# A graph layer and a routed feed-forward layer on one core: twelve feed-forward turns on rows picked by a safe threshold, with the exact search for the selected rows inside those turns

## The chip, the cores and the metric

One NeuronCore of a Trainium2 chip runs one launch. The metric is the device time in microseconds (us) of that launch; the time before is the median of three runs. The engines are TensorE (PE), VectorE (DVE), ScalarE (ACT), GpSimd (POOL) and SyncE (SP, which here only issues DMAs). Each engine works off its own instructions in order and waits on semaphores for the others.

## What is computed

There are 50000 rows of 256 numbers and 50000 edges, sorted by target. First two graph layers, then a feed-forward layer for about half of the rows:

```python
src, tgt = (edge_index[0], edge_index[1])
h = jax.nn.relu(_sage_conv(x, src, tgt, W1_l, b1, W1_r))
return _sage_conv(h, src, tgt, W2_l, b2, W2_r)
...
weights = (jnp.einsum('bsd,do->bso', x, wr) + br)[..., 0]
k = max(1, int(CAPACITY * s))
kk = k - 1 if k > 1 else 1
_, idx = jax.lax.top_k(weights, k)
sel_idx = idx[:, :kk]
sel = jnp.take_along_axis(x, sel_idx[:, :, None], axis=1)
h = jax.nn.gelu(jnp.einsum('bkd,dh->bkh', sel, w1) + b1)
y = jnp.einsum('bkh,hd->bkd', h, w2) + b2
...
y = y * w_sel[..., None]
processed = jnp.zeros_like(x).at[batch_idx, sel_idx].set(y)
return processed + x
```

`_sage_conv` is the mean over a row's neighbours times one matrix, plus a bias, plus the row times another. Both layers work on the layer norm of `x` and add their result to it. So 24999 rows, those with the largest router weight, get the feed-forward network (256 to 1024 to 256 columns); the others pass through. Which rows these are is known only when all 50000 weights are.

## The kernel before

Rows are handled in 100 groups of 500 (`NG`, `GN`), a group being 4 tiles of 125 rows. Row number 125 c + p belongs to lane (partition) p and column c, so that `stat` [125, 400, 4] holds for each row its mean, its reciprocal deviation and its weight.

**Phase A** (first graph layer) and **phase B** (second layer and router) each run 100 group turns. In phase B, for group g, PE transposes the rows (L1348) and forms the neighbour sums (L1355) into four PSUM banks (`inputs_b`), ACT copies them out as float32r high parts (L1130), DVE subtracts these from the banks to get low parts (`low_parts`, L680), and PE multiplies by the matrices in three products each (`dense`, L1363 and L1341 to L1343). PE's order is `inputs_b(g+1)`, then `outputs_b(g)`, and `inputs_b(g+1)` may write the banks only when the low parts of g are done. DVE's order in `turn_b(g)` is: two low parts, `x1_b(g-2)` (adds the dense result to the row and takes statistics, L854 to L864), two low parts, `router_b(g-2)` (weight of the row, L887 to L900). ACT writes the base of the output (row plus its layer norm), SP stores it, and POOL gathers the neighbours' rows of later groups by indirect DMAs (L395).

**The search.** When phase B is done, DVE has all weights. It turns them into ordered integers, splits these into two halves of 16 bits (L940 to L945), and finds the threshold in 16 rounds of base 4: in each, three compare-and-count instructions over [125, 400] (L961), a PE matmul with ones that sums the lanes (L1464), and small steps that pick the digit (L967 to L973). After 8 rounds the low halves are recoded (L977 to L982). Then ties at the threshold are ranked (L984 to L997), places in each lane are counted (L999 to L1003), and `next_eight` (L1007 to L1013) takes from each lane the next eight selected rows into `n_tab` and `q_tab`. SP has stored `stat` to `row_stats` meanwhile.

**Phase C**, the feed-forward turns, takes 500 rows a turn, four from each lane. POOL fetches a turn's rows (`fetch_selected`: two copies, four indirect DMAs for `sb_SG` from `row_stats` and four for `sb_X` from `result`, all L395) and stores a turn's results (`store_selected`, L478). In its list `pair(i)` is: fetch 2i+3, store 2i, fetch 2i+4, store 2i+1; the first twelve pairs also write four DMAs of left-over rows each (`list_over`, L485). DVE normalises (`norm_c`, L1037 and L1041), PE transposes (L1348), ACT and DVE make high and low parts (L1283, L1047), PE forms eight hidden blocks of 128 columns (L1497 to L1499, six matmuls each), ACT applies Gelu into `sb_GL` (L1290), DVE splits it into high (a cast, L1054) and low parts (L1056), PE multiplies by the second matrix (96 matmuls, L1341 to L1343), and DVE adds the result to the base (`result_c`, L1066). The hidden blocks use four banks, so block h waits for the Gelu of block h-4; the second product waits at its first tile for the low part of each block. There are 47 main turns and four for lanes with more than 188 selected rows.

## Time and profile before

| | |
|---|---|
| median of three runs | 3206.8 us (3205.83 to 3208.56) |
| profiled execution: time, span | 3205.87 us, 3204.2 us |
| PE, DVE, ACT, POOL busy | 94%, 79%, 53%, 64% of the span |
| TensorE clock, mean granted | 0.976 |
| ends of the phases on PE | A at 944.6, B at 1885.3, C at the end |
| feed-forward turns | 51 (408 Gelu instructions, eight a turn) |

Busy times overlap, and the share of a whole span mixes three phases with different limits. Whether an engine sets the pace is read from a stretch of one phase, and from which wait ends last there.

### The profile page before, as it was taken

How to read it: one execution, taken by the hardware profiler on the slowest of the kernel's cores; microseconds unless marked ns; L12 is line 12 of the kernel's file. 1: busy time of each engine (PE TensorE's matmuls, PEld its weight loads, DVE VectorE, ACT ScalarE, POOL GpSimd, SP SyncE). 2: the span in 40 equal slices, each digit the busy share in tenths (PEclk: the TensorE clock that was granted, in tenths of full speed). 3: DMA queues.
4: the chain of work that ended last, by engine and by line, in shares of the span. 5: the costliest groups of instructions: out<-in, count | busy, mean ns of one | idle time of the engine just before them, and what ended most of it. 6: DMA issues, size and time to landing. Idle time of an engine off the chain costs nothing.

```text
span 3204.2 us, 77214 instructions
## 1 busy us (share of the span) xinstructions
PE 3012.7 (94%) x23432; PEld 2906.5 (91%) x23433; DVE 2525.3 (79%) x8100; ACT 1706.8 (53%) x3520; POOL 2064.1 (64%) x2341
## 2 busy tenths in 40 slices
PE   2999999999989999999999952999999999999998
PEld 2999999999989999999999951999999889999997
DVE  7988888888858999999999986777777667676765
ACT  2988888888866666666666630323222222232322
POOL 5666666666636656655655612788887778787873
PEclk9999999999999999999999975999999999999999
DMA  5777777777757888888888840222222212222210
GB/s 137 189 193 191 195 193 196 193 192 191 195 162 206 241 236 234 242 235 234 240 239 234 240 122 11 40 47 41 40 46 43 43 40 52 49 45 50 48 42 22
DMA packets 471373, 447.77 MB, mean 140 GB/s; under 512 B 172083, under 2 KB 426520, under 8 KB 471314
## 3 DMA queue, kind: packets, MB, share of 16 engines
q1 hardware_dynamic: 341314, 259.25, 28.9%
q0 software_dynamic: 127600, 184.74, 24.6%
...
q14 instruction: 40, 0.33, 0.0%
...
## 4 chain that ended last, share of the span: by engine, by line
PE 77%; POOL 11%; issue 8%; DVE 3%; DMA 1%; ACT 0%; POOLq 0%; SPq 0%; DVEq 0%; ACTq 0%
PE ps L1343 15%; PE ps L1341 15%; PE ps L1342 15%; PE ps L1355 14%; PE ps L1348 6%; POOL sb_X L395 4%; PE ps L1498 3%; PE ps L1497 3%; PE ps L1499 3%; POOL sb_SG L395 2%; POOL result L478 2%; POOL rest_rows L485 2%; PE ps L1363 2%; DVE sb_G L961 1%; POOL sb_G L395 1%
## 5 line engine op out<-in xcount | busy, mean ns | idle before, releaser
L680 DVE TENSOR_TENSOR sb_U<-ps,sb_U 128x500 fp32r<-128x500 f32 x800 | 501.6, 669 | 203.1 <-ACT sb_U L1130 202.4
L395 POOL DMA_INDIRECT sb_G<-hidden,sb_idx x500 | 518.0, 1036 | 216.3 <-issue 175.6
L395 POOL DMA_INDIRECT sb_G<-in_x,sb_idx x500 | 521.1, 1042 | 175.6 <-issue 175.6
L1130 ACT ACTIVATE sb_U<-ps 128x500 fp32r<-128x500 f32 x800 | 437.1, 587 | 271.5 <-PE ps L1355 204.3
L1355 PE MATMUL ps<-sb_S,sb_G 128*128 128x100 f32 x4000 | 481.0, 276 | 31.0 <-ACT sb_G L1149 22.3
L1290 ACT ACTIVATE sb_GL<-ps,sb_fb_col 128x500 f32<-128x500 f32 x408 | 276.8, 678 | 427.0 <-PE ps L1499 401.2
L1355 PEld LDWEIGHTS ps<-sb_S,sb_G 128*128 128x128 f32 x4000 | 468.7, 194 | 32.3 <-issue 14.4
L1341 PE MATMUL ps<-sb_f_hi,sb_U 128*125 128x256 f32 x1632 | 463.0, 284 | 0.7 <-DVE sb_U L1056 0.7
L1342 PE MATMUL ps<-sb_f_lo,sb_U 128*125 128x256 f32 x1632 | 459.4, 282 | 0.0
L1343 PE MATMUL ps<-sb_f_hi,sb_U 128*125 128x256 f32 x1632 | 458.7, 281 | 0.0
L1283 ACT ACTIVATE sb_CTH<-ps 128x500 fp32r<-128x500 f32 x102 | 54.6, 585 | 529.1 <-PE ps L1348 529.1
L395 POOL DMA_INDIRECT sb_SG<-row_stats,sb_iq x204 | 279.4, 1370 | 76.1 <-issue 75.5
L395 POOL DMA_INDIRECT sb_X<-result,sb_ig x204 | 287.2, 1408 | 62.2 <-issue 62.2
L1497 PE MATMUL ps<-sb_CTH,sb_f_hi 128*128 128x500 f32 x816 | 317.4, 389 | 6.0 <-DVE sb_CTL L1047 6.0
L1498 PE MATMUL ps<-sb_CTL,sb_f_hi 128*128 128x500 f32 x816 | 318.8, 391 | 0.0
L1499 PE MATMUL ps<-sb_CTH,sb_f_lo 128*128 128x500 f32 x816 | 317.5, 389 | 0.0
L1341 PEld LDWEIGHTS ps<-sb_f_hi,sb_U 128*125 128x125 f32 x1632 | 304.3, 186 | 4.0 <-DVE sb_U L1056 1.8
L1342 PEld LDWEIGHTS ps<-sb_f_lo,sb_U 128*125 128x125 f32 x1632 | 303.9, 186 | 2.0
L1343 PEld LDWEIGHTS ps<-sb_f_hi,sb_U 128*125 128x125 f32 x1632 | 303.9, 186 | 0.0
L478 POOL DMA_INDIRECT result<-sb_G,sb_isc x204 | 250.6, 1228 | 73.7 <-issue 73.1
L1056 DVE TENSOR_TENSOR sb_U<-sb_GL,sb_U 128x500 fp32r<-128x500 f32 x408 | 281.3, 689 | 14.0
L1348 PE MATMUL ps<-sb_ident,sb_X 125*128 125x125 f32 x2008 | 258.0, 271 | 32.5 <-DVE sb_O L1041 27.3
...
## 6 DMA issues: line engine op xcount, KB each, us to landing
...
hidden<-sb_O SPq DMA_DIRECT2D x100, 448.0 KB
sb_X<-hidden SPq DMA_DIRECT2D x100, 448.0 KB
result<-sb_O SPq DMA_DIRECT2D x100, 448.0 KB
...
sb_edge_tab<-edge_records SPq DMA_DIRECT2D x500, 2.0 KB
sb_G<-in_x,sb_idx POOLq DMA_INDIRECT x500
sb_G<-hidden,sb_idx POOLq DMA_INDIRECT x500
```

Of the source, the lines that this page charges most:

```text
L395: gp.indirect_dma_start(out=out_t[:, j], out_offset=None, in_=table, in_offset=bass.IndirectOffsetOnAxis(ap=offsets[:, j:j + 1], axis=0), ...
L478: gp.indirect_dma_start(out=out, out_offset=bass.IndirectOffsetOnAxis(ap=isc[:, s, k:k + 1], axis=0), in_=YO[:, s, k, :], in_offset=None, ...
L680: v.tensor_tensor(lo[:, s, d, :], banks[bank][:, 0:GN], hi[:, s, d, :].bitcast(fp32), ALU.subtract).then_inc(e["lo"], 1)
L1130: s_.activation((XTH if own else ATH)[:, s, d, :], banks[bank][:, 0:GN], ACT.Copy).then_inc(e["hi"], 1)
L1341: t.matmul(o, lh, rh, start=first, stop=False)
L1342: t.matmul(o, lh, rl, start=False, stop=False)
L1343: return t.matmul(o, ll, rh, start=False, stop=last)
L1348: last = t.transpose(banks[d][:, R * k:R * k + R], rows[0:R, k, P * d:P * d + P], ident[0:R, 0:R])
L1355: last = t.matmul(banks[KD + d][:, NE * j:NE * j + NE], edges[:, j, P * d:P * d + P], S[:, s, j, :], start=True, stop=True)
L1497: t.matmul(o, f1_hi[:, d, at], CTH[:, d, :], start=(d == 0), stop=False)
L1498: t.matmul(o, f1_hi[:, d, at], CTL[:, d, :], start=False, stop=False)
L1499: last = t.matmul(o, f1_lo[:, d, at], CTH[:, d, :], start=False, stop=(d == KD - 1))
```

## The change

The core of the diff (lines that only rename or move are left out):

```diff
+    HEAD_OCTS, HEAD_GROUPS = 6, NG - 8
+    HEAD, HEAD_COLS = HEAD_OCTS * OCT, HEAD_GROUPS * TN
+    AFTER_HEAD = MAIN - HEAD
...
-        BG, X2, YO, BB = X[0:R], XN[0:R], G[0:R, :, 0:TN, :], O
+        BG, X2, YO, BB = sb("HB", [R, 2, TN, D]), XN[0:R], G[0:R, :, 0:TN, :], X[0:R]
+        head_key, sure = stage[0:R, 1280:1280 + NC], stage[0:R, 1280 + NC:1280 + NC + HEAD_COLS]
...
+            sp.wait_ge(b["tab"], HEAD_GROUPS)
+            for s in range(2):
+                sp.wait_ge(b[f"st{s}"], 32 * (HEAD_GROUPS // 2))
+            sp.wait_ge(c["stat_out"], 16)
+            store_stats(0, HEAD_COLS, c["stat_out"])
...
+            HEAD_PAIRS = HEAD_OCTS - 1
+            pool.wait_ge(c["stat_out"], 32)
+            for n in range(3):
+                fetch_selected(n, n % 2, n // 2 + 1, n < 2, head=True)
+            for i in range(HEAD_PAIRS - 1):
+                pair(i, 2, i > 0)
+            pool.wait_ge(c["stat_out"], 48)
+            pair(HEAD_PAIRS - 1, 1)
             pool.wait_ge(q["rest_out"], 16)
             for i in range(2 * OVER_OCTS):
...
+                if spread:
+                    last = v.bn_stats(ST[0:R, s, TN, :], stat[:, 0:HEAD_COLS, 2])
...
+            def head_total():
+                dve.wait_ge(c["total"], 1)
+                after(v.tensor_scalar(head_thr[:, :], banks[7][0:R, 0:1], 1.0 / R, None, ALU.mult), c["tied"])
+                v.scalar_tensor_tensor(key_v, w_head, head_thr[:, 0:1], bad_head, ALU.is_ge, ALU.max,
+                                       accum_out=lane_cnt[:, :]).then_inc(c["counted"], 1)
+
...
+            def head_rows():
+                dve.wait_ge(c["total"], 2)
...
+                after(v.scalar_tensor_tensor(sure_v, w_head, head_thr[:, 0:1], bad_head, ALU.is_ge, ALU.is_gt), cs)
+                after(v.tensor_tensor(head_key[:, 0:HEAD_COLS], sure, col_rank[:, 0:HEAD_COLS], ALU.mult), cs)
+                next_eight(0, head_key)
...
+            turn_b(NG - 5, 1, NG // 2 - 3, False, between=head_total)
+            turn_b(NG - 4, 0, NG // 2 - 2, False, between=head_rows)
+            turn_b(NG - 3, 1, NG // 2 - 2, False)
+            next_eight(1, head_key)
+            turn_b(NG - 2, 0, NG // 2 - 1, False, True)
+            next_eight(2, head_key)
+            low_parts(NG - 1, 1, b, range(2 * KD))
+            x1_b(NG - 3, 1, NG // 2 - 2)
+            router_b(NG - 3, 1, False)
...
+            def open_round(r):
+                m = r % 2
+                for j in range(3):
+                    last = v.tensor_scalar(dummy[j], hi if r < DIGITS else lo, trial[:, j:j + 1], 0.0, ALU.is_ge, ALU.add,
+                                           accum_out=lane_cnt3[:, j:j + 1])
+                last.then_inc(c["counted"], 1)
+                v.tensor_scalar(steps[1 - m][:, :], steps[m][:, :], 0.25, None, ALU.mult)
+
...
+            def close_round(r):
+                m = r % 2
+                dve.wait_ge(c["total"], ASKED + r + 1)
+                v.tensor_scalar(reach[:, :], banks[ask_bank(r)][0:R, 0:3], float(KSEL), 0.0, ALU.is_ge, ALU.add,
...
-            def hidden_c(n, first):
-                for h in range(KH):
+            def hidden_c(n, blocks=range(KH)):
+                for h in blocks:
                     dve.wait_ge(c["gelu"], KH * n + h + 1)
-                    if not first and h == 0:
-                        dve.wait_ge(c["m2b"], n)
-                    v.tensor_copy(HTH[:, h, :], GL[:, h % 2, :]).then_inc(c["hhi"], 1)
-                    dve.wait_ge(c["hhi"], KH * n + h + 1)
                     v.tensor_tensor(HTL[:, h, :], GL[:, h % 2, :], HTH[:, h, :].bitcast(fp32), ALU.subtract).then_inc(c["hlo"], 1)
...
+            def between(n, place):
+
+                at = 3 * (n - 1) + place - 2
+                if at == -1:
+                    ordered_bits()
+                if 1 <= at <= 2 * DIGITS:
+                    close_round(at - 1)
+                    if at == DIGITS:
+                        low_level()
+                if 0 <= at < 2 * DIGITS:
...
+            def turn_c(n, s, turn, first=False, last=False, search=False):
+                hidden_c(n, range(2))
+                if search:
+                    between(n, 1)
+                hidden_c(n, range(2, KH))
+                if search:
+                    between(n, 2)
                 if not last:
...
+            norm_c(0, 0, 0, True)
+            low_c(0)
+            x1_b(NG - 2, 0, NG // 2 - 1)
+            hidden_c(0, range(2))
+            router_b(NG - 2, 0, False)
+            x1_b(NG - 1, 1, NG // 2 - 1)
+            hidden_c(0, range(2, 4))
+            router_b(NG - 1, 1, False)
+            hidden_c(0, range(4, 6))
+            add_c(0, 0, True)
+            hidden_c(0, range(6, KH))
+            norm_c(1, 1, 0, True)
+            add_c(1, 1, True)
...
-                    s_.activation(GL[:, h % 2, :], banks[2 + h % 4][:, 0:GN], ACT.Gelu_apprx_tanh,
+                    if not first and h == 0:
+                        act.wait_ge(c["m2b"], n)
+                    s_.activation(GL[:, h % 2, :], banks[2 + h % 4][:, 0:GN], ACT.Gelu_apprx_tanh, bias=fb1_col[:, h:h + 1])
+                    s_.activation(HTH[:, h, :], banks[2 + h % 4][:, 0:GN], ACT.Gelu_apprx_tanh,
                                   bias=fb1_col[:, h:h + 1]).then_inc(c["gelu"], 1)
...
+            hidden_c(0, True, range(2))
+            sqrt_b(NG - 2, 0)
+            hidden_c(0, True, range(2, 4))
+            rows_b(NG - 2, 0, NG // 2 - 1, False)
+            sqrt_b(NG - 1, 1)
+            hidden_c(0, True, range(4, 6))
+            rows_b(NG - 1, 1, NG // 2 - 1, False)
...
+            def ask(bank, count, columns):
+
+                pe.wait_ge(c["counted"], count)
+                t.matmul(banks[bank][0:R, 0:columns.shape[1]], ones[0:R, 0:R], columns, start=True, stop=True).then_inc(c["total"], 1)
...
+                def between(place):
+                    at = 3 * (n - 1) + place - 2
+                    if place == 3 and at <= 3 * 8:
+                        pe.wait_ge(c["y"], 2 * n + 1)
+                    if 0 <= at < 2 * DIGITS:
+                        ask(ASK_BANK[place], ASKED + at + 1, lane_cnt3[:, :])
...
-            for level in range(2):
-                with pe.Fori(0, DIGITS) as i:
-                    pe.wait_ge(c["counted"], i + (DIGITS * level + 1))
-                    t.matmul(banks[0][0:R, 0:3], ones[0:R, 0:R], lane_cnt3[:, :], start=True, stop=True).then_inc(c["total"], 1)
...
```

In words. **Early rows.** From the rows of groups 0 to 91 (46000 of them) a threshold is taken: each lane's mean of the weights plus 0.75 deviations, averaged over the lanes by PE (`ask`, a matmul with ones in a bank that `dense` has not yet reached). `head_total` counts the rows over it; `head_rows` checks that even with all 4000 later rows above them they would be within the 24999, and then marks them (`sure`). Each lane's first 48 such rows fill six octets, that is twelve turns. These steps stand inside the DVE turns of groups 94 to 98. SP stores the statistics of the first 368 columns as soon as group 94's base is stored, POOL fetches from it after its last gather, and PE goes from the last `dense` into turn 0.

**Turn 0** contains on DVE and ACT the statistics and bases of the last two groups. **Turns 1 to 6** hold the 16 search rounds, three places a turn: after the second hidden block, after the eighth, and after `norm_c` and `add_c`. At each DVE closes the last round and opens the next. PE sums the counts after its sixth hidden block, after its second and after its fourth tile. Ties and places are worked out in turns 7 and 8, the number of turns in turn 9. The rows already taken are left out of the places, so that 35 main turns and the left-over ones follow.

**In every turn** ACT computes Gelu twice, into `sb_GL` and straight into the high part, in place of DVE's cast; the gathered rows lie in a buffer of their own (`sb_HB`); `norm_c` and `add_c` signal apart. In phase B a reciprocal of four columns per group replaces one of 400 columns.

**Where it shows in the order of instructions.** First DVE at group 96, before (a group's turn in phase B from its second pair of low parts on; `sb_U` holds high and low parts):

```order
L680 TENSOR_TENSOR sb_U<-ps,sb_U 128x500 x2
L887 RECIPROCAL sb_RR<-sb_RT 125x4
L889 TENSOR_SCALAR sb_RP<-sb_RR 125x4
L890 SCALAR_TENSOR_TENSOR sb_NMR<-sb_MV,sb_RR 125x4
L870 SCALAR_TENSOR_TENSOR sb_G,sb_wdot<-sb_X,sb_MV,sb_wr_row 125x256 x4
```

The same place now (`sb_stage` holds the marks and the keys of the early rows, `sb_m` the eight largest):

```order
L714 TENSOR_TENSOR sb_U<-ps,sb_U 128x500 x2
L996 TENSOR_SCALAR sb_need<-ps 125x1
L998 TENSOR_TENSOR sb_head_thr<-sb_head_thr,sb_need 125x1
L999 MEMSET sb_stage 125x32
L1000 SCALAR_TENSOR_TENSOR sb_stage<-sb_stat,sb_head_thr,sb_bad 125x368
L1001 TENSOR_TENSOR sb_stage<-sb_stage,sb_col_rank 125x368
L974 MAX sb_m<-sb_stage 125x8
L976 TENSOR_SCALAR sb_m8far<-sb_m 125x8
L977 MATCH_REPLACE sb_stage<-sb_m,sb_stage 125x400
L979 TENSOR_SCALAR sb_n_tab<-sb_m,sb_lane 125x8
L980 SCALAR_TENSOR_TENSOR sb_q_tab<-sb_m8far,sb_lane,sb_m 125x8
L927 RECIPROCAL sb_RR<-sb_RT 125x4
```

The marks and the first octet stand between the low parts of group 96 and the router of group 94.

Second ACT at the start of the feed-forward turns, before:

```order
L1283 ACTIVATE sb_CTH<-ps 128x500 x2
L1290 ACT_TABLE_LOAD
L1290 ACTIVATE sb_GL<-ps,sb_fb_col 128x500 x8
L1283 ACTIVATE sb_CTH<-ps 128x500 x2
L1290 ACTIVATE sb_GL<-ps,sb_fb_col 128x500 x8
```

Now, from the second hidden block of turn 0 on (L1446 and L1447 are the two Gelus, L1390 the square root for the last groups, L1397 their base):

```order
L1446 ACTIVATE sb_GL<-ps,sb_fb_col 128x500
L1447 ACTIVATE sb_U<-ps,sb_fb_col 128x500
L1390 ACT_TABLE_LOAD
L1390 ACTIVATE sb_RT<-sb_MV,sb_eps_col 125x4
L1446 ACT_TABLE_LOAD
L1446 ACTIVATE sb_GL<-ps,sb_fb_col 128x500
L1447 ACTIVATE sb_U<-ps,sb_fb_col 128x500
L1446 ACTIVATE sb_GL<-ps,sb_fb_col 128x500
L1447 ACTIVATE sb_U<-ps,sb_fb_col 128x500
L1397 ACTIVATE sb_O<-sb_X,sb_NMR,sb_RP 125x256 x4
L1390 ACT_TABLE_LOAD
```

Two square roots of phase B stand among the Gelus, and each brings two table loads.

Third DVE in a feed-forward turn, before (eight pairs of cast and low part run without a break, then `norm_c`):

```order
L1054 CAST sb_U<-sb_GL 128x500
L1056 TENSOR_TENSOR sb_U<-sb_GL,sb_U 128x500
L1054 CAST sb_U<-sb_GL 128x500
L1056 TENSOR_TENSOR sb_U<-sb_GL,sb_U 128x500
L1037 TENSOR_SCALAR sb_X<-sb_X,sb_SG 125x256 x4
```

Now, in turn 2 (`sb_O` holds the halves of the weights, `sb_edge_tab` is scratch):

```order
L1161 TENSOR_TENSOR sb_U<-sb_GL,sb_U 128x500 x2
L1058 TENSOR_SCALAR sb_reach,sb_digit<-ps 125x3
L1061 SCALAR_TENSOR_TENSOR sb_found<-sb_digit,sb_steps,sb_found 125x1
L1064 TENSOR_SCALAR sb_trial<-sb_steps,sb_found 125x3
L1050 TENSOR_SCALAR sb_edge_tab,sb_lane_cnt<-sb_O,sb_trial 125x400 x3
L1053 TENSOR_SCALAR sb_steps<-sb_steps 125x3
L1161 TENSOR_TENSOR sb_U<-sb_GL,sb_U 128x500 x6
```

The casts are gone, and a whole search round stands after the second low part.

## Rows read from the trace of the kernel before

**Rows 1.** Timeline of PE: start us, length, engine, line, operation, count [idle before].

```profile
1884.97 0.28 PE L1343 MATMUL ps<-sb_w2l_hi,sb_U 128*125 128x256 f32 x1
...
1999.39 0.78 PE L1497 MATMUL ps<-sb_CTH,sb_f_hi 128*128 128x500 f32 x1 [1.39 <-DVE sb_CTL L1047]
...
2024.73 0.39 PE L1497 MATMUL ps<-sb_CTH,sb_f_hi 128*128 128x500 f32 x1
...
2915.74 0.39 PE L1497 MATMUL ps<-sb_CTH,sb_f_hi 128*128 128x500 f32 x1
...
3169.11 0.39 PE L1497 MATMUL ps<-sb_CTH,sb_f_hi 128*128 128x500 f32 x1
```

**Rows 2.** Timeline of DVE, one search round; in brackets the idle time before.

```profile
1905.17 0.63 DVE L961 TENSOR_SCALAR_CACHE_REDUCE sb_G<-sb_X,sb_trial 125x400 f32<-125x400 f32 x1 [0.24 <-DVE sb_trial L956]
...
1907.58 0.16 DVE L967 TENSOR_SCALAR_CACHE_REDUCE sb_reach<-ps 125x3 f32<-125x3 f32 x1 [0.59 <-PE ps L1464]
...
1908.30 0.63 DVE L961 TENSOR_SCALAR_CACHE_REDUCE sb_G<-sb_X,sb_trial 125x400 f32<-125x400 f32 x1
```

**Rows 3.** The chain of waits, the last fetch before turn 0.

```profile
1988.26 4.29 DMA sb_X<-result,sb_ig
```

**Rows 4.** Timeline of POOL: starts of fetches 0, 1, 12, 14, 30 and 32.

```profile
1975.94 0.18 POOL L466 COPY sb_ig<-sb_n_tab 125x4 uint32<-125x4 uint32 x1 [113.76 <-DVE sb_q_tab L1013]
...
1989.54 0.20 POOL L466 COPY sb_ig<-sb_n_tab 125x4 uint32<-125x4 uint32 x1
...
2240.05 0.29 POOL L466 COPY sb_ig<-sb_n_tab 125x4 uint32<-125x4 uint32 x1
...
2288.98 0.28 POOL L466 COPY sb_ig<-sb_n_tab 125x4 uint32<-125x4 uint32 x1
...
2677.18 0.49 POOL L466 COPY sb_ig<-sb_n_tab 125x4 uint32 x1
...
2719.38 0.29 POOL L466 COPY sb_ig<-sb_n_tab 125x4 uint32 x1
```

**Rows 5.** Timeline of phase B's end, PE and DVE, groups 98 and 99.

```profile
1860.49 1.02 PE L1348 MATMUL ps<-sb_ident,sb_X 125*128 125x125 f32 x8
1861.73 1.26 DVE L680 TENSOR_TENSOR sb_U<-ps,sb_U 128x500 fp32r<-128x500 f32 x2 [0.63 <-ACT sb_U L1130]
...
1865.97 1.23 DVE L680 TENSOR_TENSOR sb_U<-ps,sb_U 128x500 fp32r<-128x500 f32 x2
...
1869.73 0.70 PE L1348 MATMUL ps<-sb_ident,sb_X 125*128 125x125 f32 x5
...
1872.74 0.36 PE L1363 MATMUL ps<-sb_bias_r,sb_ones_r 128*125 128x256 f32 x1
```

**Rows 6.** Groups of instructions, two turns from 2862 on: busy, mean ns, idle before.

```profile
L1054 DVE CAST sb_U<-sb_GL 128x500 fp32r<-128x500 f32 x16 | 7.2, 449 | 3.5 <-ACT sb_GL L1290 3.0 <-DVE sb_q_tab L1013 0.2
...
L1066 DVE SCALAR_TENSOR_TENSOR sb_G<-ps,sb_w_sel,sb_O 125x256 f32<-125x256 f32 x8 | 3.5, 479 | 4.2 <-PE ps L1343 4.2
...
L1047 DVE TENSOR_TENSOR sb_CTL<-ps,sb_CTH 128x500 fp32r<-128x500 f32 x4 | 2.5, 673 | 6.1 <-ACT sb_CTH L1283 6.1
```

**Rows 7.** Windows, the same two turns: busy us of PE, PEld, DVE, ACT, POOL.

```profile
2862.00:2908.06 46.06, 46.06 (x307) 42.39 (x306) 31.54 (x69) 12.99 (x20) 36.76 (x37) 1.00 0.21 48
```

**Rows 8.** Timeline of ACT in turn 0.

```profile
1998.64 1.28 ACT L1290 ACT_TABLE_LOAD   x1
...
2012.73 0.68 ACT L1290 ACTIVATE sb_GL<-ps,sb_fb_col 128x500 f32<-128x500 f32 x1 [0.68 <-PE ps L1499]
```

**Rows 9.** The page's costliest groups, one of ACT's: busy us, mean ns, idle before.

```profile
L1283 ACT ACTIVATE sb_CTH<-ps 128x500 fp32r<-128x500 f32 x102 | 54.6, 585 | 529.1 <-PE ps L1348 529.1
```

**Rows 10.** Timeline of PE, a wait in turn 24.

```profile
2583.73 0.33 PE L1348 MATMUL ps<-sb_ident,sb_X 125*128 125x125 f32 x1 [2.50 <-DVE sb_O L1041]
```

**Rows 11.** Windows: after the engines' busy times the granted clock, DMA share, GB/s.

```profile
1904.70:1912.70 8.00, 1.16 (x4) 0.99 (x4) 5.87 (x28) 0.00 (x0) 0.00 (x0) 0.50 0.26 100
...
2584.00:2588.00 4.00, 4.00 (x24) 4.00 (x23) 0.97 (x3) 1.17 (x2) 2.93 (x6) 0.57 0.21 52
```

More of the change, by code:

```diff
@@ L272, in repair @@
                 with sp.If(num > 0):
+                    if second:
+                        sp.wait_ge(c["y"], 2)
                     if not second:
@@ L391, in _, with fetch @@
                                       bounds_check=R - 1, oob_is_err=False).then_inc(q["row_in"], 16)
-            def fetch(out_t, table, offsets, done):
+            def fetch(out_t, table, offsets, done, rows=N):
                 for j in range(offsets.shape[1]):
@@ L469, in fetch_selected @@
                 fetch(SG[:, s], stat_dram, iq[:, s], c[f"g{s}"])
-                fetch(BG[:, s], out, ig[:, s], c[f"g{s}"])
+                rows = HEAD_GROUPS * GN if head else N
+                fetch(BG[:, s], out[0:rows, :], ig[:, s], c[f"g{s}"], rows)
             def store_selected(n, s):
@@ L846, in repair, with x1_b @@
                             step_(v.memset(dve_scrap[:, :], 0.0))
-            def x1_b(g, s, turn):
+            def x1_b(g, s, turn, spread=False):
                 dve.wait_ge(b["D"], g + 1)
@@ L862, in x1_b @@
                 v.memset(dve_scrap[:, :], 0.0)
-                for k in range(TN):
+                for k in range(TN + spread):
                     last = v.bn_aggr(MV[0:R, s, k, :], ST[0:R, s, k, :])
@@ L1030, in next_over, with norm_c @@
                 dve.sem_inc(q["waited"], 1)
-            def norm_c(n, s, turn, first):
+            def norm_c(n, s, turn, first=False):
                 dve.wait_ge(c[f"g{s}"], 2 * 16 * TN * (turn + 1))
-                if not first:
+                if first:
+                    dve.wait_ge(b["T"], KD * (NG - 1 + s))
+                else:
                     dve.wait_ge(c["T"], KD * (n - 1))
@@ L1038, in norm_c, with add_c @@
                                            ALU.subtract, ALU.mult)
+                last.then_inc(c["x2"], 1)
+            def add_c(n, s, first=False):
+                if first:
+                    dve.wait_ge(b["base"], NG - 1 + s)
                 v.tensor_copy(w_sel[:, s, :], SG[:, s, :, 2])
@@ L1068, in result_c @@
                 last.then_inc(c["y"], 1)
-            def turn_c(n, s, turn, first, last=False):
-                hidden_c(n, first and s == 0)
+            def between(n, place):
[7 more added lines that the diff above has]
+                if 0 <= at < 2 * DIGITS:
+                    open_round(at)
+                if at == 2 * DIGITS:
+                    count_ties()
+                if (n, place) == (7, 3):
+                    take_ties()
+                if (n, place) == (8, 1):
+                    place_ties()
+                if (n, place) == (8, 2):
+                    place_rows()
+                if (n, place) == (9, 1):
+                    count_turns()
+            def turn_c(n, s, turn, first=False, last=False, search=False):
[5 more added lines that the diff above has]
+                    between(n, 2)
                 if not last:
-                    norm_c(n + 1, 1 - s, turn + s, first and s == 0)
+                    norm_c(n + 1, 1 - s, turn + s)
+                    add_c(n + 1, 1 - s)
+                if search:
+                    between(n, 3)
                 result_c(n, s, turn, first, 0)
@@ L1092, in _ @@
+            dve.wait_ge(b["base"], NG)
+            repair(fb, True)
+            dve.wait_ge(fb["done"], 1)
+            turn_c(1, 1, 0, True, search=True)
+            for i in range(1, HEAD_OCTS - 1):
+                if i + 2 < HEAD_OCTS:
+                    next_eight(i + 2, head_key)
+                turn_c(2 * i, 0, i, search=True)
+                if i + 2 == HEAD_OCTS:
+                    next_eight(HEAD_OCTS, key)
+                turn_c(2 * i + 1, 1, i, search=True)
             pairs = dve.value_load(oct_n[0:1, 0:1], min_val=REST_PAIR + 1, max_val=REST_PAIR + REST_OCTS)
@@ L1245, in base_b @@
                 last.then_inc(b["base"], 1)
+            def base_b(g, s, turn, first, slots=TN):
+                sqrt_b(g, s, slots)
+                rows_b(g, s, turn, first)
             def edge_weights(g, s):
@@ L1283, in high_c, with hidden_c @@
                     s_.activation(CTH[:, d, :], banks[d][:, 0:GN], ACT.Copy).then_inc(c["hiT"], 1)
-            def turn_c(n, first, last=False):
-                for h in range(KH):
+            def hidden_c(n, first, blocks=range(KH)):
+                for h in blocks:
                     act.wait_ge(c["h1"], KH * n + h + 1)
@@ L1515, in _ @@
+            pe.wait_ge(q["w_lo"], len(weights))
             rows_c(0, 0, True)
             turn_c(0, 0, True)
-            turn_c(1, 1, False)
-            with pe.Fori(1, pairs + 1) as i:
+            repair(fb, True)
+            for n in range(1, 2 * HEAD_OCTS):
+                if n == 8:
+                    pe.wait_ge(c["tied"], 3)
+                turn_c(n, n % 2, False, False, *search(n))
+            pe.wait_ge(c["octs"], 1)
+            pairs = pe.value_load(oct_n[0:1, 0:1], min_val=REST_PAIR + 1, max_val=REST_PAIR + REST_OCTS)
```

418 lines of the change are left out of this document (242 added, 176 removed).

## The prediction

> **What bounds the kernel now.** I read the page's slices first, then PE's timeline, then the chain of waits inside the hole that the slices show. In phases B and C PE is busy without a break; between them it does next to nothing. The last dense matmul of phase B begins at 1884.97 and lasts 0.28, and the first hidden block of turn 0 begins at 1999.39 [rows 1]: a hole of 114.1 us, in which DVE works through the search and POOL then fetches turn 0. The search is a chain: a round takes 3.13 us, of which DVE waits 0.59 for PE's sum [rows 2], so 2.54 us of DVE; sixteen rounds at 3.13 are 50 of the 70.8 us between the first round and POOL's first copy [rows 2, 4], and the other 20.7 are the recoding, the ties, the places and the first octet. A fetch holds POOL 13.6 us (1975.94 to 1989.54), and its last DMA lands 4.29 after it starts [rows 3, 4].
>
> Two rates matter beside the hole. A feed-forward turn takes 23.03 us where nothing disturbs PE: eleven turns from 2915.74 to 3169.11 [rows 1]. Turn 0 takes 25.34, and the 38 turns from 2024.73 to 2915.74 take 890.99 where 38 at 23.03 would be 875.1: 15.9 us are lost there. POOL is why: a pair that also lists left-over rows takes it 48.9 us, one without 42.2 [rows 4], and PE needs 46.06 for a pair. Twelve pairs with lists put POOL 34 us behind, which uses up its lead; [rows 10] is one of the waits that follow, 2.50 us.
>
> **The change, part by part.** The sum is made against the profiled execution, 3205.87; the median is 0.9 above it. About 0.2% (6 us) is what a measurement can tell here.
>
> *The hole closes: +114.1.* PE now goes from the last dense into turn 0. What follows takes part of it back.
>
> *Phase B's body: 0.* The added reciprocal of four columns lies in the 0.63 us that DVE idles in a group's turn [rows 5]; without that cover it would cost about 0.1 a group, 10 us.
>
> *Phase B's tail: -10.5.* A group takes PE 9.24 us (1860.49 to 1869.73). DVE ends the second low parts of group 98 at 1865.97 + 1.23 = 1867.2; PE needs them when the transposes of 99 are done, at about 1870.6: a lead of 3.4. In turn 95 DVE, having finished its low parts, waits for the total that PE makes just ahead of dense(95). In the present cadence that place lies 1872.7 - 1867.2 = 5.5 us later [rows 5], and the router is queued behind the wait. Added up: the wait 6, threshold and count 0.9, a second wait 1.3, the marks with the first octet 3.5, two more octets 1.9 each (a 400-column compare-and-count is 0.63 [rows 2]): 15.5 us. Less the lead and 0.6 idle in three turns leaves 10.3, and the spread's statistics of 0.5 are partly hidden. PE's stalls would be of 3, 2.5, 3.5 and 1.5 us, in groups 96 to 99. Bounds: 3, if the waits overlap the idle times, and 18.
>
> *Handover: -4.* Transposes, high part and low parts take 2.7 if turn 0's rows are there. Before that SP must store 92% of the statistics, once group 94's base is out: by the timetable at 1866. Alone, the 0.78 MB moved in 8 us [rows 11]; amid phase B's traffic I allow up to 14. Then a fetch, 13.6, and the landing, 3: 1891 to 1897, where PE ends phase B at 1896. So 2.7 to 5.5; 4 taken. DVE stands at `norm_c(0)` meanwhile, with `x1_b(98)` queued behind.
>
> *Turn 0: -8.5, and +2.3.* Ahead of its last low part DVE has two `x1_b` (3.05 each: 4.24 from the first to the second pair of low parts, less 1.19 [rows 5]), two routers of 2.5 (what is left of a group's 9.24, less the 0.6 of preparing a later group), `add_c` of 2 (four instructions like the 0.48 of `result_c`), eight low parts at 0.67 [rows 6], and two waits of 1.7 for square roots, each behind a table load of 1.28 [rows 8]: in all 22 us, where PE has 13.4 us of work before it needs that part. 8.5 is the difference; bounds 4 and 18. The old turn 0 was itself 2.3 slow.
>
> That price counts four table loads of 1.28 each, as [rows 8] has them: the load begins with no idle time before it, though the next Gelu there waits for PE, so nothing after it can be seen. The Trainium skill (ScalarE: Activation LUTs, section "What ACT_TABLE_LOAD costs") says that every switch to another set of functions also takes a drain of about 1380 ns, 2.66 us in all. By that rule turn 0 would be some 5.5 us longer, an estimate from that page; no row before decides it.
>
> *Search turns 1 to 9: -18.* In two undisturbed turns DVE is busy 31.5 of 46.06 us [rows 7], 7.2 of them in sixteen casts [rows 6] that go. Six rounds add 15.2: 39.5 per pair, 19.8 a turn. DVE also has waits of 4.2 for the product and 6.1 for the high part per pair [rows 6], 5.1 a turn, that its order does not let it fill: 24.9 against 23.03. So 1.9 for each of turns 1 to 6, 11 us. The 20.7 us of recoding and placing fall into turns 4, 7, 8 and 9, which have some 3 us of room each: about 7. Bounds: 8, if half of the waits get filled, and 40, if each of sixteen rounds delays PE by its whole 2.54. PE's sums are small: DVE's whole wait for one was 0.59 [rows 2].
>
> *Gelu twice: 0.* A Gelu takes 0.68 [rows 8]. ACT's 102 copies of 0.585 come in pairs, and 51 pairs are busy for 54.6, 1.07 each: the second of two costs 0.1 less [rows 9]. So a pair of Gelus is 1.25, and PE makes a hidden block in 1.36 (0.68 and 0.68 idle between Gelus [rows 8]). The last low part comes 0.1 + 1.25 + 0.75 = 2.1 after the last block, and PE asks for it after seven triples, 2.5.
>
> *POOL without casts beside it: +13.* With the casts gone POOL should run near the 42.2 of a quiet pair, so 48.2 or less with lists, against 46.06: 26 us in twelve pairs. The lead is up to 30, since POOL first stalls PE after ten pairs that each lose 2.9. So most of the 15.9 returns; bounds 0 and 15.9.
>
> *Clock: -6.* After PE's wait of 2.50 [rows 10] the granted clock was at the lower level, 1.2 GHz, for most of 2584 to 2588 (mean 0.57 [rows 11]): 1.7 us lost. The tail and turn 0 have three or four waits like it. Bounds 0 and 12.
>
> The start of the program gets a clearing of `sb_HB`, a small sum and a small store; DVE and SP wait there for loads, so 0 (1 at most). The number of turns stays 51, if each lane has its 48 early rows.
>
> Sum: 114.1 - 10.5 - 4 - 8.5 + 2.3 - 18 + 13 - 6 = 82.4. 3205.87 - 82.4 = 3123.5, with 0.9 for the median 3124.
>
> **The rivals.** (a) *The search chokes the turns.* DVE is in order, and a round between hidden blocks holds up low part, Gelu and bank. For it: 24.9 of 23.03 is already over. Against it: the places are spread over a turn. At 4 us a turn more in nine turns, 3124 + 36 = 3160.
>
> (b) *The early fetch comes late.* The store of the statistics queues behind group 94's base and shares its DMA engines (share 0.26 with nothing else running [rows 11], so few engines carry it). 18 us later gives 3142. Against it: phase B's loads are running out by then.
>
> (c) *Drains at the table switches* (the rule above as a mechanism: ACT stands 1.4 longer at each of four switches, and all lie ahead of turn 0's last low part): 3130.
>
> (d) *Slower.* ACT paces the turns. If a pair of Gelus takes p, PE's stall a turn is 8p + 2.15 - 13.35; nothing up to p = 1.40, and the gain of 82 is gone when 51 turns lose 1.6 each, p = 1.60. Against it: 1.25 by rows, 1.36 even if nothing overlaps. At 1.64 the time is 3224.
>
> (e) *More comes free*: tail, turn 0 and search near their low bounds, 3093.
>
> (f) *It does nothing*: the head rows are refused, and POOL's turns go empty. Then twelve turns more would be needed, 3400. The 48 of some 83 expected rows a lane speak against it.
>
> **How the numbers follow.** Likeliest case 0.57 (its own range 3105 to 3145), (a) 0.13, (b) 0.07, (c) 0.13, (d) 0.04, (e) 0.05, (f) 0.01. The range 3098 to 3163 holds the likeliest, (b), (c) and most of (a), and leaves out (d), (f), half of (e). Faster by over 0.2%: all but (d), (f) and a case as bad as all the upper bounds together, 0.94; same 0.01; slower 0.05.
>
> **What the profile after would show.** Right: the wait between the last dense and the first hidden block is 3 to 8 us; stalls of 1.5 to 4 in the last four groups, ended by DVE's low parts; turn 0 of 30 to 34 us, with the wait at the second product; turns 1 to 6 of 24 to 26; turns from 12 on at 23.03, and hardly a wait on POOL. Wrong, if steady turns are longer than 23.1 with PE waiting for the low part, if DVE waits at `norm_c(0)` for the fetch longer than for PE, or if search turns pass 27 us.

## The result and the profile after

The changed kernel takes 3119.65 us (median of 4 runs, 3117.30 to 3123.38), the kernel before 3206.74 beside it: a ratio of 0.973, 95% interval 0.9719 to 0.9742. The forecast was 3124, with a range of 3098 to 3163. The profiled execution is one of 3117.58; against the 3205.87 of before it gains 88.3 us, and this is the number that the terms in the table below have to add up to.

First the timeline of PE in the changed kernel, the rows that answer to [rows 1] and [rows 10] (L1516 is `dense` or the second product, L1668 the first matmul of a hidden block, L1528 the neighbours' sums, L1521 transposes).

```profile
1854.68 0.99 PE L1528 MATMUL ps<-sb_S,sb_G 128*128 128x100 f32 x7 [2.67 <-DVE sb_U L714]
...
1865.45 1.04 PE L1521 MATMUL ps<-sb_ident,sb_X 125*128 125x125 f32 x8 [1.95 <-DVE sb_U L714]
...
1869.65 1.15 PE L1528 MATMUL ps<-sb_S,sb_G 128*128 128x100 f32 x4 [3.15 <-DVE sb_U L714]
...
1895.42 0.28 PE L1516 MATMUL ps<-sb_w2l_hi,sb_U 128*125 128x256 f32 x1
...
1898.43 0.50 PE L1668 MATMUL ps<-sb_CTH,sb_f_hi 128*128 128x500 f32 x1 [1.55 <-DVE sb_CTL L1156]
...
1914.90 0.58 PE L1514 MATMUL ps<-sb_f_hi,sb_U 128*125 128x256 f32 x1 [3.02 <-DVE sb_U L1161]
...
1919.11 0.57 PE L1514 MATMUL ps<-sb_f_hi,sb_U 128*125 128x256 f32 x1 [2.08 <-DVE sb_U L1161]
...
1932.25 0.39 PE L1668 MATMUL ps<-sb_CTH,sb_f_hi 128*128 128x500 f32 x1
...
2080.77 0.39 PE L1668 MATMUL ps<-sb_CTH,sb_f_hi 128*128 128x500 f32 x1
...
2153.74 0.39 PE L1668 MATMUL ps<-sb_CTH,sb_f_hi 128*128 128x500 f32 x1
...
2732.96 0.49 PE L1668 MATMUL ps<-sb_CTH,sb_f_hi 128*128 128x500 f32 x1 [2.10 <-DVE sb_CTL L1156]
...
3080.79 0.39 PE L1668 MATMUL ps<-sb_CTH,sb_f_hi 128*128 128x500 f32 x1
```

The hole of 114.1 us is 2.7 now (1895.70 to 1898.43). In its place stand small losses: three waits at the end of phase B, two in turn 0 (1898.43 to 1932.25, 33.82 us), turns 1 to 9 of 24.6 us on average (to 2153.74), and a few waits late in the listing, like that of 2.10. Forty turns from 2153.74 to 3080.79 take 927.05; forty undisturbed ones (253.37 / 11 = 23.033 each) would take 921.3.

Then windows: length, busy time of PE, PEld, DVE, ACT and POOL, granted clock (1.00 is 2.4 GHz, 0.50 is 1.2), share of the DMA engines, GB/s. They are turn 0, its last 12 us, the stretch after the third wait of phase B, turn 2 (a search turn), turn 4 and turn 11 (undisturbed).

```profile
1898.43:1932.25 33.82, 28.30 (x153) 24.64 (x153) 22.92 (x80) 20.65 (x33) 16.75 (x17) 0.85 0.25 60
...
1920.25:1932.25 12.00, 12.00 (x84) 12.00 (x84) 5.03 (x13) 1.07 (x2) 9.85 (x9) 0.80 0.19 34
...
1870.00:1874.00 4.00, 4.00 (x21) 4.00 (x21) 3.93 (x19) 3.38 (x7) 0.00 (x0) 0.51 0.50 171
...
1958.07:1981.80 23.73, 23.73 (x162) 21.89 (x160) 19.64 (x62) 10.71 (x18) 17.46 (x19) 1.00 0.20 45
...
2005.55:2033.40 27.85, 25.58 (x162) 23.01 (x160) 23.06 (x70) 10.83 (x18) 17.28 (x18) 0.94 0.18 39
...
2176.78:2199.81 23.03, 23.03 (x154) 21.19 (x153) 13.34 (x30) 11.04 (x18) 17.24 (x19) 1.00 0.21 46
```

Turn 11 answers to [rows 7]: PE is busy from end to end, DVE for 13.3 us where half of a pair was 15.8, ACT for 11.0 where it was 6.5, and the turn is 23.03 as before. Two Gelus are hidden. Turn 2 is what has to be explained: PE is busy there from end to end as well, and yet it is 0.70 longer.

With a lost stretch at the lower clock counted apart (length times one minus the granted clock), the two executions compare so:

| term | forecast | measured | from |
|---|---|---|---|
| hole | +114.1 | +114.1 | [rows 1] |
| end of phase B | -10.5 | -8.9 | waits 2.67, 1.95, 3.15; the other 1.1 without a wait, 0.2 of it for each of the two sums of the lanes |
| handover | -4 | -2.7 | 1895.70 to 1898.43 |
| turn 0, old one's slow clock | -8.5, +2.3 | -8.4, +2.3 | last low part at 1920.2, 21.8 after the start, needed after 13.4 |
| turns 1 to 9 | -18 | -12.2 | 221.5 less 9 x 23.03, less 1.7 of clock, less 0.4 that they lost before |
| POOL, turns 10 on | +13 | +9.7 | 927.05 against 936.70 before |
| clock | -6 | -6.1 | 2.0 in 1870 to 1874, 2.4 at turn 0's end, 1.7 in turn 4 |
| start of phase B, 0.5 earlier | 0 | +0.5 | `dense` of group 92: 1816.85, before 1817.34 |
| sum | 82.4 | 88.3 | |

### The profile page after: what moved, and what is told of

The parts are those of the page before. It is cut to its first block, busy times and chain, and to the rows that moved or that the text cites. A ratio compares the mean times of both kernels' runs of the same rounds, so it can differ in the third digit from the quotient of the medians.

```text
span 3115.8 us, 76806 instructions
## 1 busy us (share of the span) xinstructions
PE 3010.6 (97%) x23436; PEld 2905.3 (93%) x23437; DVE 2341.6 (75%) x7803; ACT 1940.2 (62%) x3933; POOL 2052.9 (66%) x2341
## 3 DMA queue, kind: packets, MB, share of 16 engines
q10 hardware_dynamic: 2400, 3.15, 0.3%
## 4 chain that ended last, share of the span: by engine, by line
PE 76%; POOL 11%; issue 8%; DVE 2%; DMA 1%; ACT 1%; SPq 1%; POOLq 0%; DVEq 0%; ACTq 0%
PE ps L1514 15%; PE ps L1516 15%; PE ps L1515 15%; PE ps L1528 14%; PE ps L1521 6%; POOL sb_HB L422 4%; PE ps L1668 3%; PE ps L1669 3%; PE ps L1670 3%; POOL sb_SG L422 2%; POOL result L504 2%; POOL rest_rows L511 2%; PE ps L1543 2%; POOL sb_pool_scrap L386 0%; POOL sb_G L422 0%
## 5 line engine op out<-in xcount | busy, mean ns | idle before, releaser
L1528 PE MATMUL ps<-sb_S,sb_G 128*128 128x100 f32 x4000 | 483.2, 277 | 36.2 <-ACT sb_G L1301 21.6
L1528 PEld LDWEIGHTS ps<-sb_S,sb_G 128*128 128x128 f32 x4000 | 470.6, 195 | 37.8 <-issue 20.1
L1516 PE MATMUL ps<-sb_f_hi,sb_U 128*125 128x256 f32 x1632 | 459.3, 281 | 0.0
L1446 ACT ACTIVATE sb_GL<-ps,sb_fb_col 128x500 f32<-128x500 f32 x408 | 277.4, 680 | 230.8 <-PE ps L1670 185.4
L1668 PE MATMUL ps<-sb_CTH,sb_f_hi 128*128 128x500 f32 x816 | 318.5, 390 | 5.0 <-DVE sb_CTL L1156 4.9
L422 POOL DMA_INDIRECT sb_SG<-row_stats,sb_iq x204 | 269.7, 1322 | 78.1 <-issue 78.1
L422 POOL DMA_INDIRECT sb_HB<-result,sb_ig x204 | 279.0, 1368 | 62.2 <-issue 62.2
L1516 PEld LDWEIGHTS ps<-sb_f_hi,sb_U 128*125 128x125 f32 x1632 | 304.4, 187 | 0.0
L1397 ACT ACTIVATE sb_O<-sb_X,sb_NMR,sb_RP 125x256 f32<-125x256 f32 x400 | 208.2, 592 | 134.9 <-DVE sb_NMR L930 134.9
```

The source lines that it names most:

```text
L422: gp.indirect_dma_start(out=out_t[:, j], out_offset=None, in_=table, in_offset=bass.IndirectOffsetOnAxis(ap=offsets[:, j:j + 1], axis=0), ...
L1516: return t.matmul(o, ll, rh, start=False, stop=last)
L1528: last = t.matmul(banks[KD + d][:, NE * j:NE * j + NE], edges[:, j, P * d:P * d + P], S[:, s, j, :], start=True, stop=True)
L1668: t.matmul(o, f1_hi[:, d, at], CTH[:, d, :], start=(d == 0), stop=False)
```

## The experiments

The kernel before took 3205.02 us beside experiments 1 to 4, 3204.87 beside 5 to 8 and 3206.55 beside 9, where it took 3206.74 beside the changed kernel. A difference to the changed kernel is therefore uncertain by some 2 us, and the reasons below rest on the traces. The intervals of 3, 4 and 5 touch that of the changed kernel, but their longest runs (3113.73, 3113.58 and 3116.26) stay under its shortest of 3117.30.

**1. The cast back on DVE, in the changed kernel.**

```
-  activation(GL, bank, Gelu)
-  activation(HTH, bank, Gelu).then_inc(gelu)          # ACT
+  activation(GL, bank, Gelu).then_inc(gelu)           # ACT
+  tensor_copy(HTH, GL)                                # DVE, ahead of the low part
```

> The changed kernel with DVE's cast back in place of the second Gelu; all else as in the changed kernel. My theory (the casts beside POOL are what made its list pairs slow: 49.4 us a pair in the kernel before over its twelve list pairs, 48.55 in the changed one): list pairs go back to 49.4, PE loses about 10 us more in the second half of the listing, and the 3.6 us of casts a turn cost something in the search turns, 0 to 10. Together 3130 to 3140 against 3119.7, steady turns still 23.03. Rival (POOL's gain came from the early turns or from the gathered rows' own buffer): list pairs stay at 48.5, and only the search turns grow, 3120 to 3130.

Measured: 3147.1 us, ratio to before 0.9814 (0.9798 to 0.9830), so 27 us of the gain of 87 are gone; the profiled execution, 3148.83, is 31 over that of the changed kernel. The timeline of PE (starts of turns 1 and 7) and that of POOL (starts of fetches 14 and 36, with eleven list pairs between):

```profile
1931.88 0.39 PE L1669 MATMUL ps<-sb_CTH,sb_f_hi 128*128 128x500 f32 x1
...
2096.44 0.39 PE L1669 MATMUL ps<-sb_CTH,sb_f_hi 128*128 128x500 f32 x1
```

```profile
2212.06 0.19 POOL L491 COPY sb_ig<-sb_n_tab 125x4 uint32<-125x4 uint32 x1 [1.37 <-DVE sb_X L1150]
...
2754.19 0.20 POOL L491 COPY sb_ig<-sb_n_tab 125x4 uint32<-125x4 uint32 x1
```

Six search turns take 164.6 us, 148.5 in the changed kernel (1932.25 to 2080.77): 16 us, more than the 0 to 10 expected. In these six turns PE waits for DVE's low parts sixteen times, here first, and three times in the changed kernel (us in total, times, longest):

```profile
PE ps L1515 <- DVE sb_U L1165: 10.9, 16, 0.9
```

```profile
PE ps L1514 <- DVE sb_U L1161: 1.6, 3, 0.5
```

A list pair takes 49.28 ((2754.19 - 2212.06) / 11), and from turn 10 on PE loses 18.2 us where the changed kernel loses 5.7. Both theories were too small; the first had the right two places.

**2. Gelu twice alone, in the kernel before** (the edit above the other way round).

> The kernel before with one part of the change alone: Gelu twice in place of the cast; no early turns, no own buffer. My theory: the hole stays, steady turns stay at 23.03, list pairs go from 49.4 to about 48.6 us and PE loses some 5 to 7 us to POOL in turns 1 to 38 in place of 15.9: 3195 to 3199 against 3206.7. Rival (POOL's gain belongs to another part): list pairs stay at 49.4, 3205 to 3208. Second rival (two Gelus are not hidden): steady turns above 23.1, and the time above 3210.

Measured: 3194.4 us, ratio 0.9966 (0.9953 to 0.9978): 10.6 us faster. Starts of fetches 4 and 26 of POOL, in this kernel, in the one before, and 14 and 36 in the changed one:

```profile
2041.12 0.19 POOL L466 COPY sb_ig<-sb_n_tab 125x4 uint32<-125x4 uint32 x1 [2.22 <-DVE sb_O L1041]
...
2575.50 0.20 POOL L466 COPY sb_ig<-sb_n_tab 125x4 uint32<-125x4 uint32 x1
```

```profile
2041.49 0.19 POOL L466 COPY sb_ig<-sb_n_tab 125x4 uint32<-125x4 uint32 x1 [1.37 <-DVE sb_O L1041]
...
2584.34 0.19 POOL L466 COPY sb_ig<-sb_n_tab 125x4 uint32<-125x4 uint32 x1
```

```profile
2193.11 0.19 POOL L491 COPY sb_ig<-sb_n_tab 125x4 uint32<-125x4 uint32 x1 [1.37 <-DVE sb_X L1150]
...
2728.07 0.20 POOL L491 COPY sb_ig<-sb_n_tab 125x4 uint32<-125x4 uint32 x1
```

A list pair takes 48.58 us with Gelu twice and 49.35 with the cast, 48.63 and 49.28 in the changed kernel without and with it. It is not that POOL waits less: DVE ended 2.5 us of its idle time in these eleven pairs with Gelu twice, 2.0 with the cast. Its own instructions got shorter, as 44 small ones show, the kernel before first, then this one (busy us, mean ns, idle before):

```profile
L359 POOL TENSOR_TENSOR sb_pool_scrap<-sb_ones 1x1 f32<-1x1 f32 x44 | 14.4, 328 | 3.8
```

```profile
L359 POOL TENSOR_TENSOR sb_pool_scrap<-sb_ones 1x1 f32<-1x1 f32 x44 | 9.3, 212 | 3.8
```

So the casts beside POOL cost it 0.7 us a pair, in both kernels. The Trainium skill (SBUF — State Buffer, section "Who interferes with whom") lists the cast among VectorE's operations that can shut GpSimd out of a port that the two share; the pairs agree in direction, and 0.7 us for sixteen casts is the price here.

**3. Routers, roots and bases of the last two groups behind turn 0's hidden blocks.**

```
   # DVE                                       # ACT
   hidden_c(0, range(2))                       hidden_c(0, range(8))
   x1_b(99)                                    sqrt_b(98); sqrt_b(99)
   hidden_c(0, range(2, 8)); norm_c(1)         rows_b(98); rows_b(99)
   router_b(98); router_b(99); add_c(0)        high_c(1)
   low_c(1); result_c; add_c(1); result_c
```

> The changed kernel with routers, square roots and bases of the last two groups behind the eighth hidden block of turn 0 on DVE and ACT (one switch of tables and back in place of two). Turn 0 is 33.8 us in the changed kernel, and ACT is busy there without a break from 1900.10 to 1919.48, DVE is not. My theory now: ACT's queue made turn 0 late; without it turn 0 takes 24 to 26 and the clock does not drop: 3109 to 3112 against 3119.7. Rival (it was the two additions of the last groups' results on DVE, which stay): turn 0 stays at 30 or more, 3116 to 3120. Second rival (the work only moves): turn 1 grows by what turn 0 loses, since it waits for the stores of the last bases, 3117 to 3121.

Measured: 3111.7 us, ratio 0.9703 (0.9686 to 0.9719); 7.9 less than the changed kernel. In the profiled execution, 3113.73, turn 0 takes 25.2 us, 8.6 less, and turn 1 1.7 more than before the edit; it starts turn 0 at 1902.15, 3.7 later, most of it by a lower clock in phase B, which the last section shows. What stood there is seen in ACT's timeline of the changed kernel:

```profile
1902.03 0.67 ACT L1447 ACTIVATE sb_U<-ps,sb_fb_col 128x500 fp32r<-128x500 f32 x1
1902.71 1.28 ACT L1390 ACT_TABLE_LOAD   x1
1904.01 0.30 ACT L1390 ACTIVATE sb_RT<-sb_MV,sb_eps_col 125x4 f32<-125x4 f32 x1
1904.32 1.28 ACT L1446 ACT_TABLE_LOAD   x1
1905.62 0.68 ACT L1446 ACTIVATE sb_GL<-ps,sb_fb_col 128x500 f32<-128x500 f32 x1
...
1907.88 2.08 ACT L1397 ACTIVATE sb_O<-sb_X,sb_NMR,sb_RP 125x256 f32<-125x256 f32 x4
1909.97 1.28 ACT L1390 ACT_TABLE_LOAD   x1
```

ACT works here without a gap: the third block's Gelus (from 1905.62) stand behind a table switch, a root and a switch, and the fifth block's behind four bases and then another switch, root and switch. DVE has waits for these roots and for the Gelus, so the chain goes from one queue to the other. The edit takes work off both queues (DVE's routers and `add_c` move too), so it does not tell one from the other.

**4. The router ahead of the threshold's steps in groups 95 and 96.**

```
   low_parts(g, s, b, range(KD, 2 * KD))
-  if between is not None: between()
   router_b(g - 2, s, not last)
+  if between is not None: between()
```

> The changed kernel with the threshold's and the marks' steps behind the router in DVE's turns of groups 95 and 96, no longer ahead of it. In the changed kernel DVE waits 5.75 and 2.77 us for PE's two totals, and phase B ends 10.5 later than before. My theory (the waits are what is dear, the work itself is 9 us of which 3.4 and three idle times are free): the waits fall to about 2.2 and 0, phase B ends 4 to 6 us after that of the kernel before, 3113 to 3116 against 3119.7. Rival (the work alone sets the stalls): phase B ends 9 to 11 late, 3118 to 3121.

Measured: 3111.2 us, ratio 0.9707 (0.9691 to 0.9723); 8.4 less. DVE's two waits for the totals, first in the changed kernel, then here:

```profile
1844.94 0.16 DVE L990 TENSOR_SCALAR sb_head_thr<-ps 125x1 f32<-125x1 f32 x1 [5.75 <-PE ps L1535]
...
1857.30 0.16 DVE L996 TENSOR_SCALAR sb_need<-ps 125x1 f32<-125x1 f32 x1 [2.77 <-PE ps L1535]
```

```profile
1845.74 0.16 DVE L990 TENSOR_SCALAR sb_head_thr<-ps 125x1 f32<-125x1 f32 x1 [2.62 <-PE ps L1535]
...
1855.21 0.16 DVE L996 TENSOR_SCALAR sb_need<-ps 125x1 f32<-125x1 f32 x1
```

Phase B ends at 1890.1 in place of 1895.7, with one wait of PE (2.19) left of three. The waits were the dear part, not the work.

**5. The listing over sixteen pairs of three columns.**

```
-  for i in range(12): pair(HEAD_PAIRS + i); ...; list_over(range(4 * i, 4 * i + 4))
+  for i in range(16): pair(HEAD_PAIRS + i); ...; list_over(range(3 * i, 3 * i + 3))
```

> The changed kernel with the listing of left-over rows spread over sixteen pairs of three columns in place of twelve pairs of four. A list pair takes POOL 48.9 us there, a quiet one 42.6, PE needs 46.06. My theory (PE loses time to POOL only where twelve pairs that are 2.8 too long use up a lead of some 26 us): a pair with three columns takes 47.3, sixteen lose 20 us, the lead holds, and the 5.6 us lost in turns 32 to 37 go: 3113 to 3115 against 3119.7. Rival (those turns wait for something else than the lead, or sixteen longer pairs lose it as well): 3118 to 3121, with turns above 23.1 near the end of the listing.

Measured: 3114.1 us, ratio 0.9714 (0.9701 to 0.9727); 5.6 less. From turn 10 on every turn takes 23.03. POOL's fetches 14 and 44:

```profile
2197.55 0.19 POOL L491 COPY sb_ig<-sb_n_tab 125x4 uint32<-125x4 uint32 x1 [1.36 <-DVE sb_X L1151]
...
2908.83 0.20 POOL L491 COPY sb_ig<-sb_n_tab 125x4 uint32<-125x4 uint32 x1
```

That is 47.4 us a pair, 1.36 over PE's 46.06. Sixteen such pairs use 22 us of the lead, twelve of 48.6 use 31. (In the profiled execution, 3116.26, phase B was again 3.7 later, as in experiment 3.)

**6. The two recodings behind the eighth block.** In numbers k = 3(n - 1) + place:

```
-  ordered_bits at k = 1; rounds opened at k = 2 to 17; low_level at k = 10, with a round
+  ordered_bits at k = 2; rounds opened at k = 3 to 10 and 12 to 19; low_level at k = 11, alone
```

> The changed kernel with two steps of the search moved to other places in the turns: the recoding of the weights from after the second to after the eighth hidden block of turn 1, and that of the lower halves from after the second block of turn 4, where it stood with a round, to after the eighth and alone; all later rounds come one or two places later, the ties' count in turn 7. My theory (a step between hidden blocks delays the low parts behind it by its length, one behind the last block uses DVE's slack): turn 1 from 25.8 to about 24, turn 4 from 27.85 to 24 or 25, turn 7 up by 0 to 2: 3114 to 3118 against 3119.7. Rival (DVE's time in a turn counts, not the place): turns 1 to 7 together as before, 3119 to 3121.

Measured: 3116.15 us, ratio 0.9723 (0.9710 to 0.9736), 3.5 less than the changed kernel, with intervals that overlap. Turns 1 and 4 here:

```profile
1932.64:1956.38 23.74, 23.30 (x156) 21.38 (x154) 16.79 (x40) 11.67 (x19) 18.52 (x20) 1.00 0.22 53
2003.89:2027.87 23.98, 23.62 (x160) 21.70 (x158) 20.59 (x60) 10.71 (x18) 16.41 (x17) 1.00 0.19 45
```

They took 25.82 and 27.85; turn 7 grew by 0.3. So DVE's whole time in the turns did not count, but where the recodings stood did; that the second now has a place without a round is part of the edit and is not told apart. My theory of the delayed low parts fits turn 1, where the changed kernel has three waits of 0.52 for them. In its turn 4 PE waited for something else, the counts of the round that stood behind the recoding, and then ran part of the turn at the lower clock (0.94 above, 1.7 us):

```profile
2016.21 0.38 PE L1535 MATMUL ps<-sb_lane_cnt,sb_ones 125*125 125x3 f32 x2 [2.27 <-DVE sb_edge_tab L1050]
```

Of the 5.7 us won there 1.4 went again: from turn 10 on 7.1 are lost to POOL in place of 5.7. That it has less time ahead of its lists is argued.

**7. The bases late.** The eight instructions of L1397 behind the eighth Gelu; roots, switches and routers as they were. On DVE `add_c(0)`, which waits for a base, moves with them, from ahead of the last two low parts to behind them.

> The changed kernel with the bases of the last two groups (eight instructions on ACT, 2.08 us a group) behind the eighth Gelu of turn 0; square roots, their table switches and the routers stay where they are. In the changed kernel PE waits 3.02 and 2.08 in turn 0. Theory that ACT's queue sets those waits: the wait of 2.08, which is as long as one group's bases, goes, the other stays, turn 0 takes about 31: 3115 to 3118. Rival, as in my prediction, that DVE's queue sets them: DVE's order has the same work ahead of the last low part, turn 0 stays at 33.8, 3119 to 3121.

Measured: 3119.2 us, ratio 0.9734 (0.9719 to 0.9749): no difference that this can tell. In the profiled execution turn 0 is 31.0, with one wait of 2.54 and one of 0.36 in place of 3.02 and 2.08. In the changed kernel the second wait ended with a Gelu that stood on ACT behind four bases (2.08); DVE was done with `add_c` and idle until then:

```profile
1918.38 0.68 DVE L1161 TENSOR_TENSOR sb_U<-sb_GL,sb_U 128x500 fp32r<-128x500 f32 x1 [0.75 <-ACT sb_U L1447]
```

But with `add_c` still ahead of it this low part could have begun only 0.75 earlier, so the experiment shows that bases and `add_c` together made the second wait, and not what the bases alone cost. Half of the 2.8 us won in turn 0 is lost again to POOL, 7.2 from turn 10 on in place of 5.7. By the time alone the experiment is inconclusive.

**8. The edits of 3, 4, 5 and 6 together.**

> Four edits together: routers, roots and bases of the last groups behind turn 0's hidden blocks; threshold and marks behind the router in groups 95 and 96; the listing over sixteen pairs; the recodings behind the eighth block. If the prices add up as they were measured or expected alone (8.0, 8.5, 5 and 3.5): 3093 to 3097. If the shorter stalls also keep the clock up, 3090. Rival (they share slack: an earlier start leaves less lead for POOL, and turn 1 waits for the last bases' stores): 3100 to 3106.

Measured: 3092.1 us (3090.6 to 3093.5), ratio 0.9648 (0.9635 to 0.9661); 27.5 less than the changed kernel, where the four alone add up to 25.4. There is no sign that they share slack. The first hidden block stands at 1892.70, turn 0 takes 25.1, and no turn after the ninth is longer than 23.04. This version beats both kernels.

**9. The first search place ahead of the hidden blocks,** in the kernel of 8.

```
+  if search: between(n, 1)
-  hidden_c(n, range(2))
-  if search: between(n, 1)
-  hidden_c(n, range(2, KH))
+  hidden_c(n)
```

> The kernel with the four edits, and the first of the three search places moved from after the second hidden block to ahead of the first low part of the turn. In turns 2, 3, 5 and 6 that kernel takes 23.73 to 23.84 where a turn without a round takes 23.03. My theory (the 0.7 comes from the round that stands between low parts alone: blocks come from ACT and DVE every 1.14 after it, PE made them every 1.36, and six blocks don't make up for its 2.4; the rounds behind the last block lie in DVE's slack): eight blocks and DVE's wait ahead of the first low part make up for most of it, turns 2 to 6 at 23.1 to 23.4, 3088 to 3091 against 3092.1. Rival (DVE's whole time in a turn sets it, as my prediction had it): turns 2 to 6 stay at 23.7 to 23.8, 3091 to 3094.

Measured: 3091.5 us, ratio 0.9641 (0.9628 to 0.9654): the same as 8. Turns 2 to 6 stay at 23.8 to 24.1, so my theory of their 0.7 us fell; only turn 8 (the places of the rows, which moved along) went from 25.24 to 23.70. The rival fell too: PE waits for nothing in turn 2 of the changed kernel, which the windows show. What it does there is in PE's timeline of the changed kernel, at the start and in the middle of turn 2 (L1535 is the sum of the counts):

```profile
1957.93 0.28 PE L1535 MATMUL ps<-sb_lane_cnt,sb_ones 125*125 125x3 f32 x2
1958.07 0.47 PE L1668 MATMUL ps<-sb_CTH,sb_f_hi 128*128 128x500 f32 x1
...
1966.29 0.28 PE L1535 MATMUL ps<-sb_lane_cnt,sb_ones 125*125 125x3 f32 x2
1966.43 0.47 PE L1668 MATMUL ps<-sb_CTH,sb_f_hi 128*128 128x500 f32 x1
```

Each sum takes 0.14 until the next matmul begins, and that one is 0.47 long where others are 0.39: 0.22, three times a turn, which is nearly all of the 0.70.

## Why the prediction was right, point by point

- **The hole, handover and turn 0's rows.** As forecast. DVE waited 1.50 at `norm_c(0)` for the fetch, until 1893.99:

```profile
1893.99 0.74 DVE L1141 TENSOR_SCALAR sb_X<-sb_HB,sb_SG 125x256 f32<-125x256 f32 x2 [1.50 <-DMA sb_HB<-result,sb_ig]
```

That wait, longer than any for PE, was one of my signs of being wrong, but it cost PE only 0.14, since the last `dense` began at 1895.42 and the transposes at 1895.84. The store and the fetch ran ahead of the 1896 that I had PE reach; in experiment 4, where phase B ends 5.6 earlier, the handover was no longer (1890.07 to 1892.48). Rival (b) is out.

- **End of phase B.** Right in mechanism and nearly in size: three waits of 2.67, 1.95 and 3.15 where four of 3, 2.5, 3.5 and 1.5 stood. DVE's wait of 5.75 is the 6 of the sum; its second was 2.77, not 1.3. Experiment 4 shows that the waits made most of the loss.
- **Turn 0.** The size was right (last low part 8.4 late, 8.5 forecast), the account of it only in part. Up to its last low part DVE was busy for 18.0 us and waited 3.6 for ACT, where I had 18.5 and 3.4. But only 1.3 of that were waits for the two roots; 2.3 were waits for Gelus, 1.7 of them behind the first switch, where ACT works without a gap, and ACT's bases were not in my sum. That these, with `add_c` close behind, made one wait of PE is shown by experiment 7; experiment 3 (turn 0 of 25.2) shows that these steps together made the delay, not how it splits.
- **Rival (c), drains.** Out, by the rows of ACT: a switch is 1.28, with 0.01 us ahead of the load and 0.02 behind it. The Trainium skill (ScalarE: Activation LUTs, section "What ACT_TABLE_LOAD costs") gives 2.66 with a drain; the trace differs, and the measurement decides.
- **Search turns.** The step that failed is "24.9 against 23.03", so 1.9 for each of turns 1 to 6, from waits of DVE that its order would not let it fill. They were filled: a regular search turn is 23.73, and its 0.70 are PE's own sums, which I had called small. The rounds cost 4.2 at most in these turns, in place of 11. The recodings, ties and places cost more than the 7 that I gave them: about 2 and 4 for the two recodings (experiment 6), 3.9 in turns 7 to 9. That turns 1 to 6 lose 10.3 us, close to the 11, is chance. Turn 4 took 27.85 and so passed the 27 that I had named as a sign of being wrong, by the recoding and the clock; rival (a), 4 us in each of nine turns, is out.
- **Gelu twice: 0.** Right: turns of 23.03, with ACT busy for 11.0. Rival (d) is out.
- **POOL.** Right in cause, off in size: 9.7 where 13 was forecast. A list pair is 48.63, not 48.2. The 48.2 had no row behind it: the quiet pair of 42.2 ran beside casts as well, and it was the shortest of the first five of its kind (up to 43.3). Experiment 2 has the same gain, 10.6, without the rest of the change, and 5 shows that the lead is what runs out.
- **Clock.** 6.1 where 6 was forecast.
- What the sum did not say: the search fits under the turns only because the casts are gone. Experiment 1 costs 16 us in six search turns and 2.5 in turns 7 to 9, beside 12.5 from turn 10 on.
- Slips in the working that leave the sum as it is: the 38 turns take 891.01, not 890.99; at 1.64 a pair of Gelus, rival (d) comes to 3222, not 3224; the low bounds of the three terms of rival (e) give 3102, inside the range, and 3093 only with most other terms at their best too.
